# Token lists of an expert layer: the one-hot tables stored with the group index innermost, instead of in pairs of groups

## The diff under test

The one-hot tables, `isin` and `rhs` get the 16 groups as their innermost dimension, where they had pairs of groups. VectorE's inner runs become 16 elements, where they were 2. In TensorE's reads of one group's weights and `rhs` columns, neighbouring elements stand 16 bf16 elements (32 bytes) apart, where they stood 2 elements (4 bytes) apart. `count` holds every number 16 times instead of twice; VectorE writes its first 256 elements as before, and ScalarE writes the other 1792 ahead of its first table load. The last two copies of stage 2 keep the order slab, expert, group in `lo` and `hi`, and the reads of them follow.

```diff
--- before.py
+++ after.py
@@ -1159,9 +1159,9 @@
                 dve.tensor_scalar(part[:], slot[:], P - 1, None, ALU.bitwise_and).then_inc(chain, 1)
                 dve.tensor_scalar(slot[:], slot[:], 7, None, ALU.arith_shift_right).then_inc(chain, 1)
                 dve.wait_ge(chain, 13)
-                for table, digit in ((d["lo"], part), (d["hi"], slot)):
-                    dve.tensor_copy(table.rearrange("p e s g -> p s e g"),
-                                    digit[:].rearrange("p (s e g) -> p s e g", s=SL, e=E)).then_inc(chain, 1)
+                flat = "p s e g -> p (s e g)"
+                dve.tensor_copy(d["lo"].rearrange(flat), part[:]).then_inc(chain, 1)
+                dve.tensor_copy(d["hi"].rearrange(flat), slot[:]).then_inc(chain, 1)
                 dve.wait_ge(chain, 15)
 
 
@@ -1182,7 +1182,7 @@
         a = Alloc(nc, ctx)
         ident = a.sb("ident3", [P, P])
         counti = a.sb("counti", [P, P], I32)
-        count = a.sb("count", [P, P, 2], BF16)
+        count = a.sb("count", [P, P, G], BF16)
         blki = a.sb("blki", [P, SL, G], I32)
         blk = a.sb("blk", [P, SL, G], BF16)
         pidi = a.sb("pidi", [P, 1], I32)
@@ -1196,9 +1196,9 @@
         b1 = [a.sb(f"b1_{i}", [P, FM]) for i in range(2)]
         b2 = a.sb("b2", [P, E, 256])
         ln = a.sb("ln", [P, 2, 2])
-        isin = a.sb("isin", [P, SL, G // 2, 16, 2], BF16)
-        rhs = a.sb("rhs", [P, SL, G // 2, 2, 16, 2], BF16)
-        onehot = [a.sb(f"onehot{i}", [P, G // 2, P, 2], BF16) for i in range(OH)]
+        isin = a.sb("isin", [P, SL, 16, G], BF16)
+        rhs = a.sb("rhs", [P, SL, 2, 16, G], BF16)
+        onehot = [a.sb(f"onehot{i}", [P, P, G], BF16) for i in range(OH)]
         idxf = a.sb("idxf", [P, 16])
         idx = [a.sb(f"idx{i}", [P, NT], I32) for i in range(2)]
         xg = [a.sb(f"xg{i}", [P, 4, 264]) for i in range(4)]
@@ -1226,6 +1226,7 @@
         added = [S(f"rows_added{t}") for t in range(NG)]
         st, var_ok, rstd_ok, xn_ok = S("stats3_steps"), S("variance3"), S("rstd3_ready"), S("xn_ready")
         shift_ok, first_issued = S("shift3_ready"), S("first_gathers_issued")
+        consts_wide = S("wide_count_ready")
         tp_ok, yt_ok = S("turned3"), S("yt_ready")
         f1_ok, gelu_ok, f2_ok = S("fc1_done"), S("gelu_done"), S("fc2_done")
         idxf_ok = S("idxf_ready")
@@ -1370,6 +1371,8 @@
 
             @block.scalar
             def _(act):
+                act.wait_ge(iotas, 1)
+                act.copy(count[:, 16:P, :], counti[:, 16:P].unsqueeze(2).to_broadcast([P, P - 16, G])).then_inc(consts_wide, 1)
                 act.preload_act_table_set("gelu_apprx_tanh_and_others")
 
                 def normalise(grp, r):
@@ -1435,8 +1438,8 @@
                         if s == 0:
                             te.wait_ge(rhs_ok, 3 * e + 3)
                         for g in range(G):
-                            last = te.matmul(lists[:], onehot[s % OH][:, g // 2, :, g % 2],
-                                             rhs[:, s, g // 2, :, :, g % 2].rearrange("p a t -> p (a t)"),
+                            last = te.matmul(lists[:], onehot[s % OH][:, :, g],
+                                             rhs[:, s, :, :, g].rearrange("p a t -> p (a t)"),
                                              start=s == 0 and g == 0, stop=s == SL - 1 and g == G - 1)
                         last.then_inc(oh_used, 1)
 
@@ -1502,34 +1505,32 @@
             @block.vector
             def _(dve):
                 dve.wait_ge(iotas, 3)
-                for dst, src in ((count[:], counti[:].unsqueeze(2).to_broadcast([P, P, 2])), (blk[:], blki[:]),
-                                 (pid[:], pidi[:])):
+                wide = counti[:, 0:16].unsqueeze(2).to_broadcast([P, 16, G])
+                for dst, src in ((count[:, 0:16, :], wide), (blk[:], blki[:]), (pid[:], pidi[:])):
                     dve.tensor_copy(dst, src).then_inc(consts, 1)
                 dve.wait_ge(consts, 3)
 
                 def list_rhs(e):
 
-                    hi = d["hi"][:, e].rearrange("p s (g two) -> p (s g) two", two=2)
-                    wide = [P, SL * G // 2, 16, 2]
-                    found = isin[:].rearrange("p s g t two -> p (s g) t two")
-                    named = rhs[:].rearrange("p s g a t two -> p (s g) a t two")
+                    hi = d["hi"][:, :, bass.ds(e, 1), :].rearrange("p s a g -> p s (a g)")
                     if e > 0:
                         dve.wait_ge(oh_used, e * SL)
                         dve.wait_ge(rhs_ok, 3 * e)
-                    dve.tensor_tensor(found, hi.unsqueeze(2).to_broadcast(wide),
-                                      count[:, 0:16].unsqueeze(1).to_broadcast(wide), ALU.is_equal).then_inc(rhs_ok, 1)
+                    dve.tensor_tensor(isin[:], hi.unsqueeze(2).to_broadcast([P, SL, 16, G]),
+                                      count[:, 0:16, :].unsqueeze(1).to_broadcast([P, SL, 16, G]),
+                                      ALU.is_equal).then_inc(rhs_ok, 1)
                     dve.wait_ge(rhs_ok, 3 * e + 1)
-                    numbers = blk[:].rearrange("p s (g two) -> p (s g) two", two=2)
-                    dve.tensor_tensor(named[:, :, 0], found, numbers.unsqueeze(2).to_broadcast(wide),
+                    dve.tensor_tensor(rhs[:, :, 0], isin[:], blk[:].unsqueeze(2).to_broadcast([P, SL, 16, G]),
                                       ALU.mult).then_inc(rhs_ok, 1)
-                    dve.tensor_scalar(named[:, :, 1], found, pid[:, 0:1], None, ALU.mult).then_inc(rhs_ok, 1)
+                    dve.tensor_scalar(rhs[:, :, 1], isin[:], pid[:, 0:1], None, ALU.mult).then_inc(rhs_ok, 1)
 
                 def list_onehot(e, s):
                     if e > 0 or s >= OH:
                         dve.wait_ge(oh_used, e * SL + s - OH + 1)
-                    lo = d["lo"][:, e, s, :].rearrange("p (g two) -> p g two", two=2)
-                    dve.tensor_tensor(onehot[s % OH][:], lo.unsqueeze(2).to_broadcast([P, G // 2, P, 2]),
-                                      count[:].unsqueeze(1).to_broadcast([P, G // 2, P, 2]),
+                    lo = d["lo"][:, s, bass.ds(e, 1), :].rearrange("p a g -> p (a g)")
+                    if e == 0 and s == 0:
+                        dve.wait_ge(consts_wide, 1)
+                    dve.tensor_tensor(onehot[s % OH][:], lo.unsqueeze(1).to_broadcast([P, P, G]), count[:],
                                       ALU.is_equal).then_inc(oh_ok, 1)
 
                 def list_index(e, p):
```

## The program it belongs to

```python
def _L0_ffn_ref(x, gate_w, ln_w, ln_b, fc1s, b1s, fc2s, b2s):
    xf = x.reshape(-1, d)                       # 16384 x 256
    k = int(bs * CAPACITY) // n                 # 2048 tokens for each of n = 8 experts
    scores = jax.nn.softmax(xf @ gate_w.T, axis=-1)
    vals, idx = jax.lax.top_k(scores.T, k)
    flat_idx = idx.T.reshape(-1)
    y = xf[flat_idx].reshape(k, n, d)
    ...                                         # layer norm of y, with ln_w and ln_b
    h = jnp.einsum('knd,nfd->knf', y, fc1s) + b1s
    h = jax.nn.gelu(h, approximate=True)
    out = jnp.einsum('knf,ndf->knd', h, fc2s) + b2s
    out = out * vals.T[..., None]
    xf = xf.at[flat_idx].add(out.reshape(k * n, d))
    return xf.reshape(og_shape)

x = L0_attn_hidden_states
x = _layernorm(x + _L0_attn_ref(x, ...), axis=-1)
x = _layernorm(x + _L0_ffn_ref(x, ...), axis=-1)
```

## Baseline

| | before |
|---|---|
| median of 3 runs | 4415.4 us (4411.45 to 4415.73) |
| profiled execution | 4411.45 us, span 4409.7 us |
| PE / PEld busy | 3621.9 us (82%) / 2535.3 us (57%) |
| DVE busy | 3809.4 us (86%) |
| ACT busy | 3450.5 us (78%) |
| POOL busy | 3471.0 us (79%) |
| DMA | 592.74 MB, mean 134 GB/s |

### Its profile

The page is one execution under the profiler, slowest core; times in us unless marked ns, Lnnn a source line. Parts: engine busy times, 40 slices in busy tenths (PEclk is TensorE's granted clock), DMA queues, the critical chain, the costliest instruction groups (busy, mean ns, idle before and its releaser), DMA issues. The chain is left out here.

```text
span 4409.7 us, 57988 instructions
## 1 busy us (share of the span) xinstructions
PE 3621.9 (82%) x19574; PEld 2535.3 (57%) x19574; DVE 3809.4 (86%) x4906; ACT 3450.5 (78%) x5856; POOL 3471.0 (79%) x1757
## 2 busy tenths in 40 slices
PE   8788888888888888888888888888865499999990
PEld 3455555555555555555555555555554388888880
DVE  5999999999999999999999999999995665665545
ACT  6888988898888888888888988888871265565656
POOL 3889989999899999999989999999882255555533
PEclk9899999999999999999999999999976699999995
DMA  2566666666666666666666666666652133333328
GB/s 85 137 153 163 155 152 154 162 154 157 153 150 157 152 153 162 156 157 152 167 146 158 149 153 154 152 158 154 153 133 48 59 73 64 61 62 64 64 30 309
DMA packets 179621, 592.74 MB, mean 134 GB/s; under 512 B 33392, under 2 KB 99056, under 8 KB 128128
## 3 DMA queue, kind: packets, MB, share of 16 engines
q0 software_dynamic: 70080, 332.96, 39.1%
q1 hardware_dynamic: 104640, 239.32, 15.7%
q10 hardware_dynamic: 4608, 16.78, 0.9%
HBM read 221.47 MB, written 68.68 MB: 66 GB/s over the span
## 5 line engine op out<-in xcount | busy, mean ns | idle before, releaser
L436 POOL TENSOR_TENSOR dbu<-du,bb 128x2048 f32<-128x2048 f32 x511 | 2397.1, 4726 | 202.7 <-DVE h L849 178.8
L849 DVE TENSOR_TENSOR_SCAN h<-da,hlast,dbu 128x512 f32<-128x512 f32 x1536 | 1873.7, 1264 | 27.6 <-POOL dbu L436 20.8
L492 ACT ACTIVATE da<-dl,negA 128x512 f32<-128x512 f32 x2048 | 1397.3, 693 | 216.6 <-DVE h L849 214.0
L742 PE MATMUL ht<-ident,h 128*128 128x128 f32 x8192 | 1216.8, 297 | 349.0 <-ACT pair L511 178.6
L742 PEld LDWEIGHTS ht<-ident,h 128*128 128x128 f32 x8192 | 1014.7, 153 | 761.3 <-DVE h L849 320.0
L849 DVE TENSOR_TENSOR_SCAN h<-da,dbu 128x512 f32<-128x512 f32 x512 | 593.5, 1203 | 11.6 <-ACT da L492 7.4
L511 ACT ACTIVATE pair<-ht,ct 128x512 f32<-128x512 f32 x768 | 512.0, 681 | 86.7 <-PE ht L742 84.3
L666 PE MATMUL spare<-xin,win 128*128 128x512 f32 x1024 | 491.8, 610 | 9.1 <-DMA xin<-in_xt 7.5
L675 PE MATMUL spare<-xh,conv 128*128 128x512 f32 x1024 | 463.4, 595 | 0.8 <-ACT xh L523 0.8
L857 DVE SCALAR_TENSOR_TENSOR pair<-ht,ct,pair 128x512 f32<-128x512 f32 x544 | 393.4, 728 | 50.7 <-PE ht L742 50.6
L1410 ACT ACTIVATE hraw<-f,b 128x512 f32<-128x512 f32 x256 | 176.3, 689 | 260.8 <-PE f L1468 244.9
(11 more groups left out here) (183 smaller groups left out, 5576.6 us busy)
## 6 DMA issues: line engine op xcount, KB each, us to landing
acc<-pair POOLq DMA_DIRECT2D x190, 1024.0 KB, 7.3
bb<-b_rows SPq DMA_DIRECT2D x128, 1024.0 KB, 5.1
acc<-acc POOLq DMA_DIRECT2D x64, 1024.0 KB, 8.6
dl<-du POOLq DMA_DIRECT2D x62, 512.0 KB, 7.7
xin<-in_xt SPq DMA_DIRECT2D x32, 512.0 KB, 8.4
xres<-in_x SPq DMA_DIRECT2D x32, 512.0 KB, 8.7
x_scores<-xres SPq DMA_DIRECT2D x32, 512.0 KB, 3.0
sums<-xres SPq DMA_DIRECT2D x32, 512.0 KB, 4.0
```

The lines of the kernel that those rows point to most:

```text
L436: pool.tensor_tensor(dbu[n % 2][:], du[q][:], bb[part % 2][:, m:m + 1, :].to_broadcast([P, DT, CH]), ALU.mult).then_inc(dbu_done, 1)
L492: act.activation(da[DA_SLOT[m]][:], dl[q][:, dt, :], ACT.Exp, scale=negA[:, dt, n:n + 1]).then_inc(exp_done, 1)
L742: last = te.transpose(ht[HT_SLOT[m]][:, dt * P:(dt + 1) * P], h[n % 2][:, dt, b * P:(b + 1) * P], ident[:])
L849: dve.tensor_tensor_scan(h[n % 2][:, dt, :], da[DA_SLOT[n * DT + dt]][:], dbu[n % 2][:, dt, :], start, ALU.mult, ALU.add).then_inc(scan_do ...
```

## Measured

Run time went up by 1.1%.

| | before | after |
|---|---|---|
| median | 4415.56 us (4411.45 to 4422.15, 4 runs) | 4465.22 us (4460.66 to 4470.19, 4 runs) |
| ratio | | 1.0111, 95% interval 1.0094 to 1.0129 |
| span of the profiled execution | 4409.7 us | 4464.1 us |
| expert stage, from GpSimd's first instruction in it to the first row normalised behind it | 3458.70 to 4319.9: 861.2 us | 3464.82 to 4374.1: 909.3 us |
| PE / PEld busy | 3621.9 / 2535.3 us | 3693.0 / 2602.6 us |

The kernel is 1.1% slower, by 49.7 us. The expert stage alone is 48.1 us longer. It also starts 6.1 us later in this profile. Of the code ahead of it the change touches only the two table copies, which take 0.69 us each in both traces.

The account below looks back on a forecast made before the run. The prediction took TensorE to bound the expert stage: slower list matmul reads add 22.4 us in the stretch and 0.4 in the opening, all else 0, so 4415 + 23 = 4438 us, range 4413 to 4475.

Parts of the forecast that it names:

- TensorE sets the end of the expert stage, VectorE has slack: Expert stage, 3497 to 4161 us: TensorE busy 662.97 of 664.00 us, so its longer work lengthens the kernel; VectorE busy 409.06.
- The reading of operands, not TensorE's clock, sets the pace of the list matmuls: List matmuls: 25 ns each at full clock, 29 at half clock in the opening, so operand reading sets their pace.
- Reads half as fast, 25 ns more for each matmul, 22.4 us: Expert stretch: operands read 32 bytes apart taken as half as fast, 25 ns more for each of 896 list matmuls.
- the far case: List matmul reads at a quarter of the pace: 75 ns each, 67 us in the stretch, 2 to 4 in opening, 4485 us.
- Both operands slow, one price: List matmuls: weights and streamed columns both read 32 bytes apart, priced as one 25 ns addition for each matmul.
- Nothing else changes on TensorE: Expert stage: beyond slower list matmul reads, the sum holds no further TensorE term, and none for its clock.
- VectorE gains nothing from inner runs of 16: One-hot operations on VectorE: already at double rate, only the first 11 wide operations, some 12 us, exposed; effect 0.
- ScalarE's wide copy costs nothing: Before the first one-hot: ScalarE's new copy, 1.90 us, runs beside three VectorE operations; effect 0.
- The opening, 0.4 us: First 128 list matmuls: a slab's 0.61 us sits inside the one-hot's 1.15 us, so only the last slab shows, 0.4 us.
- The sum of 23 us: Whole kernel: 22.4 us in the stretch, 0.4 in the opening, other terms 0; 4415 + 23 = 4438 us.

## Afterwards

### Why the prediction had the cause right and the size too small

What was measured: the kernel went from 4415.56 to 4465.22 us, ratio 1.0111 (1.0094 to 1.0129). The main cause is that TensorE reads the operands of its list matmuls (those that make the token lists, each with 128 one-hot columns as weights and 32 streamed columns) slowly when neighbouring elements stand 32 bytes apart: one matmul follows another after 66 ns, where it was 25, and 896 of them lie in a stretch in which TensorE has no idle time. That is 37 of the 48.1 us by which the expert stage grew. About 10 are TensorE's granted clock, which falls to half at seven of the eight bursts of 64 such matmuls, and 0.6 are the opening, in which the first expert's list is made. Two steps of the forecast failed: it took the 25 ns between two list matmuls for reading time and doubled them, which gave 22.4 us, and it put nothing for the clock. Two experiments show that it is the reads: with the one-hot weights alone in the new layout the kernel took 4461.8 us, and with the streamed columns alone 4455.6 us, beside 4421.4 us before on the same chip.

1. *TensorE sets the end of the expert stage, VectorE has slack: right.* TensorE was busy 662.97 of 664.00 us before and 689.44 of 689.50 us after (from 3510.5 to 4200 us); VectorE 409 and 402 us in the same stretches.

2. *The reading of operands, not TensorE's clock, sets the pace of the list matmuls: true after the change, not shown for the pace before it.* Before, they followed each other after 25 ns at full clock and 28 at half, with the last one's length of 0.19 us there (the forecast had 29, with the length from full clock). That shows that the clock hardly counts, and the forecast took from it that the reads do. But ahead of the expert stage, also at half clock, stand matmuls with packed weights and only 3 streamed columns:

```profile
3388.66 0.38 PE L1082 MATMUL reach<-col_cnt,partitions_of_expert 128*128 128x3 bf16 x8 [0.28 <-DVE col_cnt L1116]
```

(0.38 - 0.167) / 7 = 30 ns: no faster than with 32 columns, so the streamed columns did not set the pace before, and neither did the 4 bytes between the weights. What does, the load of 128 weights however they are spaced or some other cost that each matmul has, no run tells. Once the elements stand 32 bytes apart, the reads do set it, at either clock: the last 25 list matmuls of a burst, which ended behind the fall, took 1.65 us, 66 ns each. With both operands 8 bytes apart it was 34 ns at full clock (64 in 2.31 us), and (0.71 - 0.19) / 15 = 35 at half clock in the opening (16 in 0.71 us).

3. *Reads half as fast, 25 ns more for each matmul, 22.4 us: the wrong size.* It was 41 ns more, a factor of 2.6 and not 2, and 37 us. No row before showed the distance of 32 bytes, and the factor of two was only assumed, though a factor of four was named as the far case. It was also laid on a pace that the streamed reads did not set, so that no factor on it could be right but by chance: at 32 bytes the reads have a price of their own for each element. With distances of 4, 8, 16 and 32 bytes the runs gave 25, 34, 61 and 66 ns. With the streamed columns alone 32 bytes apart each of their elements costs 1.8 to 1.9 ns: with the columns streamed twice, 64 for 32, a matmul took 118 ns for 61. SBUF — State Buffer (the Trainium skill, under Door 1: The DMA port swizzle), which the forecast cited for a penalty where each read goes to another 16-byte line, agrees in that: 16 bytes cost 61 ns and 32 bytes hardly more. The same note of the Trainium skill has full bandwidth from two hits on a line on, and here two elements to a line cost 34 ns against 25, so the measurement decides. That 16-byte lines are the mechanism is borne out by where the step lies, and not seen directly.

4. *Both operands slow, one price: right, for a reason that was not given.* The forecast priced a matmul once and did not ask whether weights and streamed columns add. With only the weights 32 bytes apart it was 63 ns, with only the streamed columns 61, with both 66. That fits two reads that go on side by side, of which the slower one nearly sets the pace. A forecast that had added them would have been too high, and a repair of one of them would have gained 3.5 or 7.2 of the 48.1 us.

5. *Nothing else changes on TensorE: wrong, a missing term of about 10 us.* Before, the clock stayed at full through every burst of 64, which took 1.77 us. A slow burst takes 4.4 us, and at seven of the eight the clock falls to half, late in the burst or at its end, for 27.3 us in all. The list matmuls keep their pace there, 6.0 us of it; the transposes and the second-layer matmuls slow down: eight transposes took 1.93 us behind such a burst, and 1.06 behind one of 32. Half the pace in the other 21.3 us is 10.7 us by estimate. With the same work cut into bursts of 32, of 2.3 us each, but for the first burst of 64, the clock stayed at 1.00 over the whole stretch, an expert took 105.23 us for 106.39, and the stage 900.1 for 909.3. The fall came with TensorE busy for the whole of 4.40 us. TensorE: Matmul & The Clock Gate (the Trainium skill, HAM oscillation — how this bites in real kernels) tells of such falls behind idle gaps; here a burst of slow, thin matmuls brought one without any gap.

6. *VectorE gains nothing from inner runs of 16: right.* A one-hot took 1217 ns before and 1219 after, and the first operation of `rhs` 1224 in both. At pairs it already ran at double the rate of the f32 operation of that size, which took 2.29 us.

7. *ScalarE's wide copy costs nothing: right.* It took 1.68 us and ended at 3467.43, ahead of the first one-hot at 3469.65.

8. *The opening, 0.4 us: the right form, short by the size of the reads.* It is 0.64. The 16 slow matmuls of a slab (one of the eight parts of a list) fit into the 1.15 us that VectorE needs for the next one-hot, and only the last slab shows: 15 x (66 - 28) = 570 ns and a longer last one.

The sum of 23 us was thus short by 15 us of reads and 10 of clock, and the forecast of 4438 us by 27 us. The time lay inside the range of 4413 to 4475 by luck: the range had been left wide for a factor that no row could give, and it held no term for the clock.

### What to carry to other kernels

When a layout is chosen for VectorE, look at how far apart TensorE will find the neighbouring elements of both its operands: pairs of bf16 gave VectorE its double rate and TensorE its fast reads, longer runs gave VectorE nothing and slowed TensorE by a factor of 2.6. For small matmuls whose pace is set by reads, price the change at the element (at 32 bytes 1.9 ns for each streamed one and 0.5 for each weight, where a matmul of 32 columns used to go by in 25 ns), take the slower of weights and stream and not their sum, do not scale the old pace before a row shows what sets it, and then ask what the longer burst does to the granted clock of the work behind it. If such slow matmuls have to stay, cutting them into short bursts between dense ones can give part of the loss back: 9 of 48 us of the stage here.

### What the runs showed that was not expected

- The pace of a 128 x 128 bf16 matmul with 32 columns at 4, 8, 16 and 32 bytes between the elements of both operands: 25, 34, 61 and 66 ns. Even 8 bytes can be measured in the whole kernel: ratio 1.0021 (1.0011 to 1.003).
- Slow weights and slow columns do not add: 63 ns, 61 ns and, together, 66 ns. That 128 weights and 32 columns cost the same is a matter of this shape: 0.5 ns for a weight, 1.9 for a streamed element.
- At half clock a matmul with packed weights and 3 streamed columns follows the last one after 30 ns, and a list matmul before the change, with 32 columns, after 28: at that size the streamed columns are not what is paid for, until their elements stand far apart.
- TensorE's clock fell to half (1.2 GHz) at 100% busy, at seven of eight bursts of 64 list matmuls in 4.4 us, and at none of those of 32 in 2.3 us. Why the first burst of 64 brought no fall is open.
